# Four fused layers on one core: operations re-ordered at the layers' ends, and matmuls added at the start

### What is the reference?

```python
x = narrow_cross_attention(x, ctx) + x          # 77 text keys + 435 further keys, softmax each
n = layer_norm(x, g1, b1); x = x + attention(n, n, wq, wk, wv, wo, bo)
n = layer_norm(x, g2, b2); x = x + attention(n, ctx, wq, wk, wv, wo, bo)
h = layer_norm(x, g3, b3) @ w1 + c1
a, gate = split(h, 2)
x = x + (a * gelu(gate)) @ w2 + c2              # exact gelu
```

### What does the change do?

The context of the third layer is loaded when the second has two steps fewer behind it (S1 - 2). The weighted sums of the third layer's last two steps are issued in halves, between the turned scores, and the feed-forward's first rows are spread over the last two steps. GpSimd takes the power for the feed-forward's second batch one step earlier. In the feed-forward, ScalarE scales the LayerNorm's rows (VectorE did), VectorE takes the statistics one turn earlier, and the loop is one turn shorter. In the second layer the weighted sums wait for the read of `px` ahead of the part that writes it. At the start, queries come first in the lists of ScalarE and the DMA queue, and matmuls are added whose products nothing reads. The third layer's weight copies (`opening`, steps 28 to 39, not shown) are cut in halves, and the table of the tiles' addresses (not shown) is new.

```diff
@@
-    with eng.Fori(1, B - 1) as b:
+    with eng.Fori(1, B - 2) as b:
         body(b)
-    body(B - 1)
+    for b in range(B - 2, B):
+        body(b)
@@
+def is_late(b):
+    return isinstance(b, int) and b >= B - 2
@@
+    def act_rows(self, act, m):
+
+        nc, g = self.nc, self.gains
+        act.wait_ge(self.t_ready, m + 1)
+        for part, x, rows, at in ((0, self.psum[:, 0:SQ], P, 0), (1, self.psum[0:EXT, SQ:2 * SQ], EXT, 2)):
+            nc.scalar.activation(self.n32[part][:], x, ACT.Identity, scale=g[0:rows, at:at + 1],
+                                 bias=g[0:rows, at + 1:at + 2]).then_inc(self.n32_ready, 1)
+        for part, rows, slot in ((0, P, 0), (1, EXT, 2)):
+            act.wait_ge(self.n32_ready, 2 * m + part)
+            nc.scalar.activation(self.nt[0:rows, slot], self.n32[part][:], ACT.Copy).then_inc(self.n_hi, 1)
+    def dve_low_rows(self, dve, m):
+        nc = self.nc
+        dve.wait_ge(self.n_hi, 2 * m)
+        nc.vector.tensor_tensor(self.nt[:, 1], self.n32[0][:], self.nt[:, 0].bitcast(FP32), ALU.subtract)
+        dve.wait_ge(self.n_hi, 2 * m + 1)
+        lo = self.nt[2 * REST:EXT, 2]
+        nc.vector.tensor_tensor(lo, self.n32[1][2 * REST:EXT], lo.bitcast(FP32),
+                                ALU.subtract).then_inc(self.n_ready, 1)
@@
             pe.wait_ge(exp_done, 2 * e + 2)
-            if output_at(e + 3) is not None:
-                pe.wait_ge(y_taken, output_at(e + 3) + 1)
             for x in range(2):
+                if x == 1 and output_at(e + 3) is not None:
+                    pe.wait_ge(y_taken, output_at(e + 3) + 1)
                 for kt in range(KT):
@@
                 maximum(d - 1, i)
-        def split_first():
-            low_queries_keys(0)
         def rest(d):
-            if here(d) and d > 0:
+            if here(d) and d > 1:
                 low_queries_keys(d)
@@
-        return dict(opening=opening, part=part, rest=rest, split_first=split_first)
+        return dict(opening=opening, part=part, rest=rest, split=low_queries_keys)
@@
-        def weighted_sums(e):
-
...
+        def sums_half(e, n):
+            if n == 0:
+                if e == 0:
+                    pe.wait_ge(*ahead["pv_read"])
+                    pe.wait_ge(ones_set, 1)
+                wait(pe, ot_ready, e)
+                pe.wait_ge(v_copied, e + 1)
+            pe.wait_ge(exp_done, SLOTS * e + 2 * n + 2)
+            for x in range(2):
+                if n == 0 and x == 1 and e == 0:
+                    pe.wait_ge(*ahead["finished"])
+                if n == 0 and x == 1 and output_at(e + 2) is not None:
+                    pe.wait_ge(y_taken, output_at(e + 2) + 1)
+                for kt in (2 * n, 2 * n + 1):
+                    for t in range(4):
+                        mm((pv, px)[x][t * 32:(t + 1) * 32, 0:SQ],
+                           v[:, e % 2, kt, t * D1 + x * 32:t * D1 + (x + 1) * 32], probs[:, t, kt, :],
+                           start=kt == 0, stop=kt == KT - 1)
+        def sum_dens(e):
@@
             if here(d - 2):
-                weighted_sums(d - 2)
+                if d < ALL:
+                    sums_half(d - 2, 0)
+                sums_half(d - 2, 1)
+                sum_dens(d - 2)
             if here(d - 1):
@@
-        return dict(part=part, rest=rest)
+        return dict(part=part, rest=rest, first_half=lambda d: sums_half(d - 2, 0))
@@
                     low_queries(d)
-                if norm_at(d, LN_SPLIT):
-                    ln.dve_lo(dve, norm_at(d, LN_SPLIT), nt)
+            if s == 1 and norm_at(d, LN_SPLIT):
+                ln.dve_lo(dve, norm_at(d, LN_SPLIT), nt)
             if s == 1 and d > 1 and norm_at(d, LN_STATS):
@@
                 s = d - 29
-                pool.wait_ge(w_hi, 3)
+                pool.wait_ge(w_hi, 3 + s // 2)
                 nc.gpsimd.tensor_tensor(wk[1][:, s], raws["wk"][:, s], wk[0][:, s].bitcast(FP32),
...
                 s, cols = (d - 34) // 2, slice((d % 2) * (INNER // 2), (d % 2 + 1) * (INNER // 2))
-                pool.wait_ge(w_hi, 4)
+                pool.wait_ge(w_hi, 5 + s)
                 nc.gpsimd.tensor_tensor(wv[1][:, s, cols], raws["wv"][:, s, cols], wv[0][:, s, cols].bitcast(FP32),
                                         ALU.subtract).then_inc(wv_done, 1)
-            if d == 38:
-                nc.gpsimd.memset(negmax[:], 0.0).then_inc(negmax_zeroed, 1)
             if d == 39:
...
                                             ALU.subtract).then_inc(c_ready, 1)
+                nc.gpsimd.memset(negmax[:], 0.0).then_inc(negmax_zeroed, 1)
@@
     first_ready, first_hi, first_read = sem("first_ready"), sem("first_hi"), sem("first_read")
+    warm = sem("warm")
     zeroed, v_marked, marks_placed = sem("zeroed"), sem("v_marked"), sem("marks_placed")
@@
              (2, 1): ("q", 1), (2, 3): ("rest", 1), (3, 1): ("v2", 1), (4, 1): ("v3", 1)}
+    FILLED = {(0, 3): 8, (1, 2): 4, (1, 3): 8, (2, 0): 4, (2, 2): 4}
     PLAN = {(0, 1): "ip", (0, 3): "text", (1, 1): "q", (1, 3): "rest", (2, 3): "v0", (3, 1): "v1", (3, 3): "v2",
@@
                 stack_queries(0, group)
-            for group in range(2):
                 stack_keys(0, group)
@@
+            pe.wait_ge(warm, 1)
+            zeros = negmax[:, 0].rearrange("p q c -> p (q c)")
+            for _ in range(5):
+                mm(pj[:, 0:SQ], zeros[:, 0:P], zeros, start=True, stop=True)
+            project_first("q")
+            for _ in range(6):
+                mm(pst[:, 0, 0:SQ], wq[:, 0, 0:P], nts[0][:, 0, :], start=True, stop=True)
             for what in AHEAD:
-                project_first(what)
+                if what != "q":
+                    project_first(what)
+            pe.wait_ge(q_low, 1)
+            for _ in range(10):
+                mm(pj[:, 0:SQ], wq[:, 0, 0:P], nts[0][:, 0, :], start=True, stop=True)
@@
+        def fill_early(n, bank):
+
+            use, read = (("ip", 1), pj_read) if bank is pj else (("v1", 1), px_read)
+            pe.wait_ge(read, (pj_uses if bank is pj else px_uses)[use] + 1)
+            for _ in range(n):
+                mm(bank[:, 0:SQ], k4[:, 0, 0:P], k4[:, 0, 0:SQ], start=True, stop=True)
@@
                 fill(t, s)
+            if (t, s) in FILLED:
+                fill_early(FILLED[t, s], pj if t == 0 else px)
@@
-        def high_weights_and_inputs():
+        def high_inputs():
@@
+        def high_values():
             act.wait_ge(wv_in, 16)
@@
         def begin():
-            high_weights_and_inputs()
+            high_inputs()
+            take_first("q")
+            high_values()
             for what in AHEAD:
-                take_first(what)
+                if what != "q":
+                    take_first(what)
@@
                 low_weights_and_inputs(part)
-            low_first("q")
+            for what in ("q", "ip", "text"):
+                low_first(what)
             low_weights_and_inputs(5)
...
             mark(vs[0])
-            for what in ("ip", "text", "rest"):
-                low_first(what)
+            low_first("rest")
@@
         def begin():
+            nc.gpsimd.memset(negmax[:], 0.0).then_inc(warm, 1)
             nc.gpsimd.memset(q_stack[:], 0.0).then_inc(zeroed, 1)
-            nc.gpsimd.memset(negmax[:], 0.0)
             nc.gpsimd.memset(recip[:], 0.0)
@@
             if not is_last(b):
-                ln.act_hi(act, b + 1)
+                ln.act_rows(act, b + 1)
@@
-        def batch(b):
+        def rows(b):
             if not is_first(b) and not is_last(b):
-                ln.dve_stats(dve, b + 1)
                 ln.dve_xhat(dve, b + 1)
...
                                                op1=ALU.mult).then_inc(hidden_ready, 1)
+            if not is_late(b):
+                ln.dve_stats(dve, b + 2)
             if not is_last(b):
-                ln.dve_n32(dve, b + 1)
-                ln.dve_lo(dve, b + 1)
+                ln.dve_low_rows(dve, b + 1)
+        def add(b):
             dve.wait_ge(y_ready, b + 1)
...
-        return dict(opening=opening, scale_first=scale_first, batch=batch)
+        def batch(b):
+            rows(b)
+            add(b)
+        return dict(opening=opening, scale_first=scale_first, rows=rows, add=add, batch=batch)
...
                 ln.pool_rstd(pool, 0)
-            if k == 5:
+            if k == 4:
                 ln.pool_rstd(pool, 1)
@@
             cross["load_small"]()
-            own["wait_projected"](S1)
+            own["wait_projected"](S1 - 2)
             cross["load_context"](0)
@@
             cross["rest"](2)
-            for d in range(3, S2 + 1):
+            for d in range(3, S2):
                 if d == FF_OPEN + 3:
@@
                     last["opening"]()
-            for s in range(4):
-                cross["part"](S2 + 1, s)
-                last["first_rows"](s)
+            cross["part"](S2, 0)
+            cross["part"](S2, 1)
+            last["first_rows"](0)
+            cross["part"](S2, 2)
```

(38 more changed lines are left out.)

### What does the profiler show before the change?

The page is one execution under the profiler, slowest core; times in us unless marked ns, Lnnn a source line. Parts: engine busy times, 40 slices in busy tenths (PEclk is TensorE's granted clock), DMA queues, the critical chain, the costliest instruction groups (busy, mean ns, idle before and its releaser), DMA issues.

```text
span 1564.4 us, 40782 instructions
## 1 busy us (share of the span) xinstructions
PE 1493.7 (95%) x17920; PEld 1178.3 (75%) x17920; DVE 1086.0 (69%) x1519; ACT 772.0 (49%) x1059; POOL 440.0 (28%) x393
## 2 busy tenths in 40 slices
PE   7999999999999999998999999999999999999788
PEld 5566666567888887877778878887877878877588
DVE  6777787866777777776667676666767666776466
ACT  3666666764454455553354444444443444443323
POOL 3433345431232213442122122122222212222200
PEclk7999999999999999999999999999999999999899
DMA  4322231200000200002010101001010200000000
GB/s 143 108 60 61 60 110 45 90 3 23 2 2 2 94 2 6 2 3 55 23 28 2 29 2 29 1 2 29 2 28 2 55 20 1 2 2 1 1 13 22
DMA packets 27211, 45.51 MB, mean 29 GB/s; under 512 B 7392, under 2 KB 15520, under 8 KB 26656
## 3 DMA queue, kind: packets, MB, share of 16 engines
q1 hardware_dynamic: 27040, 42.96, 9.4%
HBM read 29.51 MB, written 1.31 MB: 20 GB/s over the span
## 4 chain that ended last, share of the span: by engine, by line
PE 74%; DVE 9%; ACT 8%; issue 6%; POOL 2%; DMA 1%; SPq 0%; ACTq 0%; POOLq 0%; DVEq 0%
PE a_pj L993 7%; PE a_pj L981 5%; PE a_pj L514 4%; PE a_pv L1015 4%; PE a_px L1015 4%; PE a_px L555 3%; PE l_px L1646 3%; PE l_pst L1558 3%; PE a_px L1030 3%; ACT l_probs L1772 3%; PE a_pv L541 2%; PE a_pscore L925 2%; PE a_pst L946 2%; PE a_px L541 2%; PE a_pj L523 2%
## 5 line engine op out<-in xcount | busy, mean ns | idle before, releaser
L1264 POOL TENSOR_TENSOR a_key_sum<-a_probs 128x512 f32<-128x512 f32 x120 | 161.0, 1346 | 478.2 <-ACT a_probs L1083 478.2
L1167 DVE TENSOR_REDUCE a_negmax<-a_pscore 128x2 f32<-128x1024 f32 x160 | 195.6, 1223 | 99.3 <-PE a_pscore L925 99.2
L1083 ACT ACTIVATE a_probs<-a_pst 128x1024 f32<-128x1024 f32 x160 | 164.2, 1026 | 172.1 <-PE a_pst L952 171.5
L1889 DVE TENSOR_REDUCE l_negmax<-l_pscore 128x2 f32<-128x154 f32 x320 | 201.6, 683 | 44.5 <-PE l_pscore L1543 44.0
L1772 ACT ACTIVATE l_probs<-l_pst 128x1024 f32<-128x1024 f32 x160 | 164.2, 1026 | 82.7 <-PE l_pst L1558 82.2
L736 POOL TENSOR_TENSOR a_key_sum<-a_probs 128x1024 f32<-128x1024 f32 x40 | 96.4, 2409 | 235.4 <-ACT a_probs L603 235.4
L675 DVE TENSOR_REDUCE a_negmax<-a_pscore 128x4 f32<-128x1024 f32 x80 | 97.7, 1221 | 45.8 <-PE a_pscore L472 45.7
L993 PE MATMUL a_pj<-a_wv_hi,a_ct 128*128 128x256 f32 x640 | 112.4, 288 | 0.8
L1192 DVE RECIPROCAL a_recip<-a_pv 128x256 f32<-128x256 f32 x40 | 70.3, 1756 | 46.9 <-PE a_pv L1021 46.9
L603 ACT ACTIVATE a_probs<-a_pst 128x1024 f32<-128x1024 f32 x80 | 82.0, 1025 | 41.3 <-PE a_pst L498 41.2
L687 DVE RECIPROCAL a_recip<-a_pv 128x256 f32<-128x256 f32 x40 | 70.3, 1757 | 41.4 <-PE a_pv L546 41.0
(11 more groups left out here) (244 smaller groups left out, 3609.4 us busy)
## 6 DMA issues: line engine op xcount, KB each, us to landing
l_ct<-in_ctx_t SPq DMA_DIRECT2D x8, 512.0 KB, 4.8
l_k_stack<-l_k_hi SPq DMA_DIRECT2D x64, 64.0 KB, 2.1
a_ct<-in_ctx_t SPq DMA_DIRECT2D x8, 512.0 KB, 4.8
a_ct<-in_ctx_t SPq DMA_DIRECT2D x16, 256.0 KB, 5.6
l_q_stack<-l_q_hi SPq DMA_DIRECT2D x80, 32.0 KB, 1.9
a_raw_wv<-in_a_wv SPq DMA_DIRECT2D x2, 1280.0 KB, 8.5
l_x<-in_x_t SPq DMA_DIRECT2D x8, 256.0 KB, 4.6
l_k_stack<-l_k_lo SPq DMA_DIRECT2D x32, 64.0 KB, 2.1
```

What stands on the lines that cost most here:

```text
L1083: nc.scalar.activation(probs[:, 2 * i:2 * i + 2, 2 * n:2 * n + 2, :], pst[:].rearrange("p h (k q) -> p h k q", k=2), ACT.Exp, scale=SCALE) ...
L1167: nc.vector.tensor_reduce(to, pscore[:], AX.X, ALU.max, negate=True).then_inc(max_done, 1)
L1264: nc.gpsimd.tensor_tensor(key_sums[n][:, two], probs[:, two, 2 * n, :], probs[:, two, 2 * n + 1, :], ALU.add).then_inc(half_summed, 1)
L1889: last = nc.vector.tensor_reduce(to[:, :, k], pscores[s % 2][:, :, keys], AX.X, ALU.max, negate=True)
```

### How fast was the old version?

| | us |
|---|---|
| median of 3 runs (lowest to highest) | 1563.05 (1561.41 to 1568.91) |
| profiled execution | 1566.24 |
| its span | 1564.4 |
| PE busy in the span | 1493.7 (95%) |
| DVE busy | 1086.0 (69%) |
| ACT busy | 772.0 (49%) |
| POOL busy | 440.0 (28%) |
| PE share of the chain that ended last | 74% |

### What was expected?

PE was taken as the bound, idling behind other engines' in-order lists or running at a lower clock. Terms 3 + 4.8 + 6.3 + 2.5 + 3 + 2 + 4.7 + 4 + 1 = 31 us gave 1532; less a sixth, 1537, range 1528 to 1550.

### Faster or slower?

The edit saved 2.3% of the run time.

The changed kernel takes 1528.66 us (median of four runs, 1527.6 to 1530.95), the kernel before, timed with it, 1564.51 us. The ratio is 0.9771, with a 95% interval of 0.9743 to 0.9799: 35.9 us less, where the forecast's middle was 27 us less; it lies inside the predicted range, 0.7 us above its lower end.

The account below looks back on a forecast made before the run.

Parts of the forecast that it names:

- The power on GpSimd one step earlier: Near the end of layer three: removes PE's 6.29 us of idle time and about 2.5 us of slow matmuls.
- Sums in halves, rows spread, VectorE not waiting for the last attention output: End of layer three: halved sums and spread rows fill other PE idle time, 3 us; VectorE no longer waiting, 2 us.
- ScalarE scaling the feed-forward's rows: Feed-forward: PE's 4.3 us of waits for low parts hide behind the output product, 4 us gained.
- Layer two's weighted sums: Layer two: seven waits of the weighted sums for the residual add, 4.7 us, should vanish behind the sums' first half.
- The context loaded two steps sooner: Boundary of layers two and three: removes all 4.79 us that PE idles behind a VectorE maximum; counted as 4.8 us.
- The start: Start of the kernel: added products fill PE's idle time and keep the granted clock near 1.00, 3 us gained.
- The boundary of layers one and two: First boundary between layers: about 1 us gained, with no wait named.
- The sixth taken off: Whole kernel: a sixth off the gain for waits coming back elsewhere (exp of last slots, ScalarE's longer list), 1532 to 1537 us.

### Why was the prediction right in its outcome, and which steps of it failed?

The forecast was 1537 us, within 1528 to 1550, from a sum of 31 us with a sixth taken off. The measured 1528.7 (35.9 us less, ratio 0.977) lies 0.7 us above the lower end, and that it lies inside is in part luck: single terms were off by up to 6.5 us, both ways, and partly cancel. The main cause of the outcome is that PE, the bound all along, lost idle time which in-order lists of VectorE, GpSimd and ScalarE had given it: its unfilled time fell from 70.7 to 44.4 us (5.0 of these 26.3 us at the start, where matmuls that nothing reads fill the gap), and fewer matmuls ran at half clock. No single edit holds half of it; the largest is the power taken one step earlier, 7.7 us. Three edits put back one at a time cost 7.7, 5.1 and 4.7 us in their stages; the other gains are read from the traces.

- **The power on GpSimd one step earlier.** Counted as 6.3 us of idle time and 2.5 of slow matmuls. With the power put back alone, VectorE waited 5.79 us for it, PE 4.43, and that step took 7.7 us more, its matmuls at a granted clock of 0.67 over 15 us. Right, sized 1.1 too high.
- **Sums in halves, rows spread, VectorE not waiting for the last attention output.** Counted as 5 us. From the 39th step of layer three to the first feed-forward output 9.4 us were gained, 7.7 of them the power's; the 1.7 left and the 1.5 of the first feed-forward turn make 3.2. Which of the three gave it is open: they were not tried apart, and no run shows the prediction's split into 3 and 2.
- **ScalarE scaling the feed-forward's rows.** Counted as 4 us. With the scaling back on VectorE the feed-forward took 4.7 us more. Right; the size was short because a wait of 0.56 us lengthened a turn by 0.82.
- **Layer two's weighted sums.** Counted as 4.7 us in seven waits. The layer's steps gained 7.4: seven times about 0.74, which is 5.1, and twice 0.8 in the two steps in which ScalarE had copied 128x2560 weights in one operation of 2.33 us, and now copies half in 1.27. The second term was in the change and was left out. Both are read from the traces, where they stand the same in all seven kernels with these edits; neither was tried alone, and the new table of the tiles' addresses was not ruled out.
- **The context loaded two steps sooner: this step failed.** It was said to take all of PE's 4.79 us away, because VectorE's list waits for the load. The boundary gained 0.4 us, and the wait was 4.51. Only 1.28 us of VectorE's time there had been the transfer; the rest was its own conversion and splitting of the context (0.76 + 2.36 us) ahead of the maximum. With the load put back alone PE's wait was 4.6 us and the boundary 0.1 us longer: the early start let GpSimd begin 0.19 us ahead of VectorE, and VectorE's subtraction took 1.75 us where it takes 0.68 when it begins first. With the maximum listed ahead of that work the wait moved to the key projection, 4.9 us long. So VectorE's own work on the context, and not the load, is what PE waits for.
- **Layer three's steps: a term that was missed.** 6.5 us were gained there. The diff moves the low part of the normalised rows behind a row maximum, which neither the description of the change nor the prediction names. With the low part of the normalised rows (1.00 us on VectorE) put back ahead of the second maximum, layer three took 5.1 us more; the other 1.4 us stay unexplained. The wait list of before had shown it: 12.6 us in twelve waits for the maxima, of which the prediction used the one of 6.3.
- **The start.** Counted as 3 us, traced as 2.4. Without the added products the fourth step came at 55.6 us, against 53.1 with them and 55.4 before, and the granted clock between 20 and 39 us was 0.68 against 0.85. Neither the direction nor the size is firm: six kernels with the same start reached that step at 51.9 to 62.3 us, four of them earlier than the two without the products. With the products the granted clock in that window was 0.50 to 0.91.
- **The boundary of layers one and two.** Counted as 1, with no wait named, traced as 1.6, the same in all seven kernels with the edit. A wait of 1.4 us of PE for VectorE's splitting of layer two's queries and keys is gone there, and the diff moves that splitting; it was not tried alone.
- **Chance.** 2.7 of the traced 36.7 us come from a stretch at lower clock (0.83 over 20 us) near 255 us that the execution before had and the one after had not. In five of six further kernels with this change in layer one, a loss of that size came at another of its steps.
- **The sixth taken off.** It stood for waits that come back elsewhere. Hardly any did: one of 1.1 us, of the weighted sums for ScalarE's exp at the end of layer three, is new. The missed terms (6.5 in layer three, 1.6 for the weight copies) outweighed the failed one, of whose 4.8 us 0.4 came.

### What carries over to other kernels?

Read a line of waits by its count: twelve waits with a longest one of half the total are two findings, and the small ones that return each batch can be worth as much as the large one. Before a load is moved ahead, subtract from the wait what the waiting engine does with the data; at most what is left of it, here 1.3 of 4.8 us, is the load's. When PE is the bound, look for instructions that an in-order engine runs ahead of what releases PE next: one of 1.00 us cost 0.76 to 0.79 us each time here, and moving it by one place was an edit of one line. And when one edit's median is moved by clock as much as by the edit, compare the stage that it touches between the same two matmuls of both traces.

### What did the runs show of the hardware?

A wait of PE costs more than the idle time shown. In layer three seven steps with a wait of about 0.51 us took 0.76 to 0.79 us longer each, and in the feed-forward a wait of 0.56 us made a turn 0.82 longer. In both the difference is 0.2 to 0.3 us; that it is the pipeline running empty and filling again is argued, not shown.

VectorE and GpSimd stretch each other. A 128x512 fp32 subtraction on VectorE took 0.68 us when it began ahead of GpSimd's and 1.75 when it began behind it; a conversion of that size took 0.42 us alone, and two of them 2.75 beside GpSimd's work. The Trainium skill, page "SBUF — State Buffer", section "SBUF: two separate sides", says that the two engines share a pair of ports under an exclusive lock, which whoever starts first holds for its whole instruction (a VectorE instruction takes part when it has two inputs in SBUF, as this subtraction has, or runs in a mode that uses both ports). The trace agrees: a lead of 0.19 us of GpSimd went with 1.07 us more on VectorE.

The granted clock differs between executions of one kernel: four of the kernel with the low part put back had 0.986 to 0.996 on average, and took 1547.7 to 1535.3 us. Stretches at half clock came with PE's long waits (around one of 4.4 us the granted clock was 0.67 over 15 us), but some came in layer one while PE was busy 19.3 of 20 us (0.83). With the same start and the same added products the window from 20 to 39 us was granted 0.85 in one trace and 0.50 in another, and the fourth step then came 9.2 us later. A difference of 2 us between two medians has to be read beside that.
